# Spreading a roped key over sixteen heads: one transfer or four

**Profiler page.** One profiled execution on the slowest core, in us unless ns is written; L12 is line 12 of the kernel. 1 busy time (PEld: TensorE's weight loads), 2 busy tenths in 40 slices (PEclk: granted clock), 3 DMA queues, 4 the chain that ended last, 5 costly groups with the idle time before them and its releaser, 6 DMA issues.

```text
span 4401.8 us, 93962 instructions
## 1 busy us (share of the span) xinstructions
PE 3922.5 (89%) x32551; PEld 2775.0 (63%) x32871; DVE 3005.0 (68%) x6830; ACT 1804.2 (41%) x3244; POOL 699.0 (16%) x1288
## 2 busy tenths in 40 slices
PE   3898998888999898999889988889988989989898
PEld 1566666666666666766666666666666666666665
DVE  3576676676676766666766766766766666767675
ACT  1444444444444444444444444444444444444442
POOL 0111111111111111111111111111111111111110
PEclk9899999999999999999999999999999999999999
DMA  2000000000000000000000000000000000000000
GB/s 48 12 13 13 4 13 14 13 14 13 4 14 14 13 13 14 4 14 13 14 13 4 14 14 13 14 13 4 14 14 13 13 14 4 14 13 14 13 12 4
DMA packets 69605, 55.02 MB, mean 13 GB/s; under 512 B 15664, under 2 KB 68656, under 8 KB 69104
## 3 DMA queue, kind: packets, MB, share of 16 engines
q1 hardware_dynamic: 69104, 48.10, 5.9%
HBM read 9.29 MB, written 4.19 MB: 3 GB/s over the span
## 4 chain that ended last, share of the span: by engine, by line
issue 75%; POOL 14%; PE 6%; DVE 2%; DMA 1%; POOLq 1%; SPq 0%; ACT 0%; DVEq 0%; ACTq 0%
POOL full L1382 8%; POOL rstd L1360 2%; PE sk L555 1%; POOL kstack L1375 1%; PE by_dve L605 1%; PE sq L539 1%; DMA k1T<-shift_b 1%; POOL rest_k L1371 1%; POOL kstack L1374 0%; POOL ksfull L1382 0%; POOL idle_p L1356 0%; SPq L425 0%; PE by_act L610 0%; POOL kstack L1369 0%; PE sq L542 0%
## 5 line engine op out<-in xcount | busy, mean ns | idle before, releaser
L916 ACT ACTIVATE probs<-sk 128x512 f32<-128x512 f32 x1152 | 673.8, 596 | 803.4 <-PE sk L558 674.3
L1079 DVE TENSOR_REDUCE negs_b<-sq 128x2 f32<-128x512 f32 (+1 forms) x768 | 510.4, 685 | 183.2 <-PE sq L542 175.1
L1382 POOL TENSOR_TENSOR full<-full,swapped 128x256 f32<-128x256 f32 x512 | 371.7, 726 | 1597.2 <-DVE swapped L1157 1587.7
L1108 DVE RECIPROCAL rb<-by_dve 128x256 f32<-128x256 f32 x256 | 449.5, 1756 | 121.0 <-PE by_dve L572 121.0
L1360 POOL TENSOR_TENSOR rstd<-var,minus_half 128x2 f32<-128x2 f32 (+1 forms) x161 | 122.8, 763 | 1863.1 <-DVE var L1067 1484.1
L555 PE MATMUL sk<-qT,kwT 128*128 128x128 f32 (+1 forms) x2048 | 401.8, 333 | 1.4 <-DMA qT<-shift_b 1.3
L555 PE MATMUL sk<-qT,k1T 128*128 128x128 f32 (+1 forms) x2048 | 401.0, 330 | 0.8 <-DMA qT<-shift_b 0.8
L1154 DVE TENSOR_TENSOR full<-by_dve,cosx 128x384 f32<-128x384 f32 x512 | 283.9, 554 | 158.4 <-PE by_dve L605 122.6
L542 PE MATMUL sq<-mask_q,ident_h 128*128 128x256 bf16 (+1 forms) x1152 | 365.9, 318 | 0.0
L558 PE MATMUL sk<-mask_k,ident_h 128*128 128x256 bf16 (+1 forms) x1152 | 356.1, 309 | 0.0
L555 PEld LDWEIGHTS sk<-qT,k1T 128*128 128x128 f32 x2048 | 308.7, 191 | 55.5 <-ACT probs L916 6.3
(11 more groups left out here) (223 smaller groups left out, 7007.4 us busy)
## 6 DMA issues: line engine op xcount, KB each, us to landing
k1T<-shift_b SPq DMA_DIRECT2D x32, 1024.0 KB, 9.1
x<-L_attn_a_x SPq DMA_DIRECT2D x32, 128.0 KB, 3.0
out<-y SPq DMA_DIRECT2D x32, 128.0 KB, 1.8
qT<-shift_b SPq DMA_DIRECT2D x64, 16.0 KB, 2.1
wselk<-L_attn_b_w_selk SPq DMA_DIRECT2D x1, 512.0 KB, 5.5
wwink<-L_attn_b_w_wink SPq DMA_DIRECT2D x1, 512.0 KB, 5.8
wlora<-L_attn_b_w_dq_rope SPq DMA_DIRECT2D x1, 384.0 KB, 4.3
before<-c_before SPq DMA_DIRECT2D x1, 256.0 KB, 2.7
```

The lines of the kernel that those rows point to most:

```text
L916: act.activation(probs[:, half_of_probs(use["t"], g), t, :], sk[n % 2][:, :], ACT.Exp, scale=use["scale"]).then_inc(s["probs"], 1)
L1079: dve.tensor_reduce(dst[:, int(m % PIECES > 0), first + hs[0]:first + hs[-1] + 1], sq[n % 2][:, :].rearrange("p (j w) -> p j w", w=w), AX_ ...
L1108: then(dve.reciprocal(rd, b[:, T:2 * T]))
L1382: pool.tensor_tensor(dst, dst, swapped[:, begun("roped", (name, n)) % 2, :, :], ALU.add)\
```

**Starting point.**

| | before |
| --- | --- |
| median of 3 runs | 4410.21 us |
| the profiled execution's own time | 4403.75 us |
| its span | 4401.8 us |
| TensorE (PE) busy | 3922.5 us (89%) |
| VectorE (DVE) busy | 3005.0 us (68%) |
| ScalarE (ACT) busy | 1804.2 us (41%) |
| GpSimd (POOL) busy | 699.0 us (16%) |
| spreading the key, each transfer, issue to landing | 1024.0 KB, 9.1 us (median of 32) |
| mean granted TensorE clock | 0.95 |

**Computes.**

```python
q = jnp.concatenate([q_nope, q_rope], axis=-1)
ckv = _rms(x @ w_ckv, g_kvnorm)
k_nope = (ckv @ w_dk_nope).reshape(B, T, N_HEAD, NOPE).transpose(0, 2, 1, 3)
k_rope = (x @ w_krope).reshape(B, T, 1, ROPE_D).transpose(0, 2, 1, 3) / N_HEAD
k_rope = _rope(k_rope, cos, sin)
k1 = jnp.concatenate([k_nope, jnp.broadcast_to(k_rope, (B, N_HEAD, T, ROPE_D))], axis=-1)
a1 = _attn(q, k1, v1, causal=True)
```

**Modification.** The one transfer of the shared key to 16 heads becomes four transfers, each to 4 heads. Each has a semaphore of its own. The first scores of each group wait for the semaphore of their group, where before B_max1:0 alone waited for the one semaphore. All four are issued where the one was issued, one after the other. The bytes moved are the same.

```diff
-    ..., "k_spread": {"B_krT": 16},
+    ..., **{f"k_spread{g}": {"B_krT": 16} for g in range(NG)},
...
                 def spread_keys(_):
 
                     sp.wait_ge(*at(i, *emptied("B_krT")))
-                    sp.dma_start(k1T[0:ROPE, :, :], krT[0:ROPE, :].unsqueeze(1).broadcast_to((ROPE, H, T)))\
-                        .then_inc(s["k_spread"], 16)
+                    for g in range(NG):
+                        sp.dma_start(k1T[0:ROPE, G * g:G * g + G, :], krT[0:ROPE, :].unsqueeze(1).broadcast_to((ROPE, G, T)))\
+                            .then_inc(s[f"k_spread{g}"], 16)
...
                 def b_max1(m):
 
                     g = m // PIECES
-                    if m == 0:
-                        pe.wait_ge(*at(i, "k_spread", 16))
                     if m % PIECES == 0:
+                        pe.wait_ge(*at(i, f"k_spread{g}", 16))
                         taken(*max([("B_qT", 2 * g + 1), ("B_kn", g // 2)], key=ORDER.index))
                     max_scores("B_max1", m, USES["1"])
```

More of the change, by code:

```diff
@@ L101 @@
     "x_loaded": {"A_norm": 16}, "x_used": {"A_out": 1}, "kept": {"B_keep": 1}, "stored": {"F1_out": 16},
-    "low_left": {"A_m": 1}, "shift_set": {"A_m": 1}, "shifted": {"B_m1": 16, "B_m3": 16}, "k_spread": {"B_krT": 16},
+    "low_left": {"A_m": 1}, "shift_set": {"A_m": 1}, "shifted": {"B_m1": 16, "B_m3": 16}, **{f"k_spread{g}": {"B_krT": 16} for g in range(NG)},
     "tanh": {"F0_h": 1, "F1_h": 1},
```

**Effect.** Faster: a run takes 2.8% less time than it did.

The change made the kernel faster: 4288.49 us (median of 4 runs, 4280.38 to 4290.54) against 4410.03 us before (4 runs), a ratio of 0.9719 with a 95% interval of 0.9702 to 0.9736. That is 121.5 us less. The profiled execution took 4287.62 us, its span is 4285.6 us, 116.2 us less than before.

What follows compares the result with a forecast made beforehand. TensorE was taken to bound the kernel. Wait (3.45 us) and clock (2.7 us) bound the gain at 6.1 us a turn, of which 4.75 us arrive; times 32, about 152 us, giving 4258 us, range 4232 to 4312.

Steps and rivals of the forecast that it cites:

- the wait: TensorE's wait for the spread of the roped keys before the first scores: 3.45 us a turn, 110.4 us in all, should vanish.
- the clock: Behind the wait, granted clock 0.51 for 5.60 us of busy TensorE; at full clock 2.7 us less a turn.
- The first quarter lands before it is asked for: Served in order of issue, the first 256 KB land by about 2024, before TensorE asks at 2025.4.
- the way to slower: Four transfers share the engines, the first lands with the last, 2 us later: 64 us more, 4474 us; slower 0.03.
- The stretch behind the wait shortens by 4.75 us: TensorE reaches the work that started at 2035.05 at about 2030.3, 4.75 us earlier, out of a bound of 6.1 us.
- the new waits: VectorE's ranks and hidden layer, and a bank it frees for TensorE's third hidden chunk, hold back 1.35 us a turn.
- Multiplying this by 32: The 4.75 us won in the turn read, taken for all 32 turns: about 152 us.
- The price of three more issues and waits: Three more TensorE waits a turn and three more issues on idle SyncE cost little.

**Why the prediction was right in the wait and too high in the clock.**

The main cause of the gain is that TensorE no longer waits for the roped keys. Before, it stood idle for them for 110.4 us in 32 turns; after, no such wait is left. In all TensorE is idle for 89.8 us less and busy for 26.4 us less, which is the 116.2 us by which the span is shorter. When the first scores were made to wait for all four transfers again, the kernel took 4370.4 us against 4288.5 us, so some 80 us of the gain hang on the first scores' own semaphore. Of the other 43 us, 33 are a shorter wait (77.3 instead of 110.4 us), because four transfers end about 1 us sooner than one. The forecast was 4258 us (4232 to 4312) and the result is 4288.5 us: inside the range, with a gain of 121.5 us instead of 152.

- The first quarter lands before it is asked for: right. It was put at about 4 us behind the issue. In the changed kernel the four parts landed 3.4, 4.9, 6.4 and 7.9 us behind the first issue (medians), and TensorE comes at 5.7 us. The first transfer is served before the later ones, so the way to slower, that all four land at the end, did not come about. By the Trainium skill, page "DMA: Bandwidth & Descriptors", section "Queues, rings and completion order", each DMA engine takes the descriptors of a ring in their order; the landings of the four parts, 1.5 us apart, agree.
- The stretch behind the wait shortens by 4.75 us, with a new wait of about a microsecond for VectorE's bank: right in size in a turn whose clock stays up. In the turn read, TensorE reached the second score step 10.30 us behind the issue instead of 14.94 us, 4.64 us sooner. The 22 turns without a later fall took 128.3 us against 133.15 us before, 4.85 us less. That this comes so close is in part luck: the clock's share of it was put too high and the new waits' as well.
- Multiplying this by 32 was the weakest step, and in it the term that was mis-sized is the clock. The granted clock fell from 1.00 to about 0.50 behind the wait, and the forecast took 2.7 us a turn for that, some 86 us, as given back in full. The fall did vanish in all turns. But first, the turn that was read had one of the long falls: over 32 turns the clock was low there for 167.3 us, of which TensorE was busy for 147.4 us, worth 74 us. Second, in 9 of 31 turns a fall came about 11 us later instead, in the plain attention's first scores, and those turns took 132.9 us, hardly less than before. These falls lasted 10.2 us on average, worth 5.1 us each; nine times the 4.6 us by which these turns are longer is 41 us, more than the 30 us that are missing. In the turns the low time fell by 78 us, from 420 to 341 us, and the record shows 26.4 us less of TensorE's busy time, 0.8 us a turn.
- The new waits were taken as 1.35 us a turn, 43 us. The wait for VectorE's bank became 15.8 us and one for a copy of ScalarE's grew by 7.9 us, some 23 us together; what all other waits gained and lost nearly cancels (2.8 us less). This error went the other way and hid part of the clock's.
- The price of three more issues and waits: right that it is small, and in part there was a gain. Four transfers together are done about 1 us sooner than the one of sixteen heads, and with all four waited for the kernel took 4370.4 us against 4413.9 us. When the first scores wait for their own part this no longer matters: one transfer of 4 heads and one of 12 took 4286.6 us.

That the later falls come in place of the one behind the wait shows in the counts. Where the clock falls behind the wait, a fall in the plain attention's first scores is rare: in none of the 31 turns that have them in the kernel before, and in 1 with all four transfers waited for, a turn without a fall behind the wait. Where it does not, the later fall came in 9 of 31 turns with four transfers, in 7 with two, and in 17 with the wait of the kernel before filled with dummy matmuls.

That the clock is the term that missed was tested from both sides. With the wait of the kernel before filled with dummy matmuls the clock no longer fell behind it, yet the kernel took 4450.4 us against 4413.9 us. The turns with a later fall took 137.1 us and those without 131.6 us, and longer waits elsewhere took their part too. With dummy matmuls in the later place too, it took 4380.0 us with 28 us more work. On the changed kernel itself, dummy matmuls in the later place removed the falls there (9 turns to none) but cost 19 us net: their own 28 us and another wait, 20 us longer, took back what the clock gave, and some 15 us stay open. So the later falls are enough to explain what is missing, but dummy matmuls are no way to get it back.

The Trainium skill, page "TensorE: Matmul & The Clock Gate", section "What's actually happening", calls the throttled state the default, which activity releases; the filled wait, at 1.00 instead of 0.51 behind it, agrees. Its section "A second HAM failure mode: psum-queue depth-cycling" tells of a kernel whose short idle moments between groups of matmuls made the clock swing. The falls in the plain attention's scores, after 3.19 us busy of 3.50 us, look like it, and dummy matmuls there took them away in every turn.

**What to carry to other kernels.**

When one transfer feeds several readers that come one after another, give the first reader a part and a semaphore of its own; two parts did here what four did. Read from the windows how much had landed when the reader began to wait. Count the idle time that a change removes in full, less the waits that move up behind it (23 of 110 us here), but the clock that it seems to give back only in part: where one fall was removed, another came about 11 us later in 9 of 31 turns. So sum the low-clock time over whole turns and not behind one wait, and keep apart what lies ahead of the first turn.

**What the runs showed of the hardware.**

- A transfer of 1024 KB inside SBUF, of 1 KB packets, moved at some 150 GB/s as one and at some 175 GB/s as four of 256 KB issued back to back; it landed 9.1 us behind its issue as one, and 7.9 us behind the first issue as four. The runs do not show why.
- After the change the clock fell in the plain attention's scores in 9 of 31 turns, in the one read behind a stretch of 3.50 us in which TensorE was idle for only 0.31 us, and did not fall in the other turns with the same instructions. What decides between them was not found.
- Added matmuls moved the time in both directions: 14 a turn in a wait that was idle cost 36.5 us, and 4 more a turn elsewhere won some 70 us back.
